# Local attention: masking two heads in a row and scaling their maxima in one operation

## The diff under test

In `l1f_vector`, both heads' masked maxima are computed one after the other at the even step, and one operation scales the two pairs of maxima (128x4 instead of 128x2 elements). What an even step held after its masking comes after both heads' masking now. In `l1f_scalar`, the exponentials of a head wait for its pair's count.

```diff
@@ l1f_vector, masked_max(n, h)
             out.then_inc(k.l_taken, 1)
-            dve.wait_ge(k.l_taken, H + 1 + FREE)
-            dve.scalar_tensor_tensor(k.l_nmax[:, h % 4, :], k.l_max[:, h % 4, :], -1.0, k.l_rnq[:, n % 2, :, h],
+
+        def largest(n, h):
+            H, s = i * (NB * LH) + (n * LH + h), slice(h % 4, h % 4 + 2)
+            dve.wait_ge(k.l_taken, H + 2 + FREE)
+            dve.scalar_tensor_tensor(k.l_nmax[:, s, :], k.l_max[:, s, :], -1.0,
+                                     k.l_rnq[:, n % 2, :, h:h + 2].rearrange("p t h -> p h t"),
                                      ALU.mult, ALU.mult).then_inc(k.l_max_ready, 1)
@@ l1f_vector, the step loop
-            if n < NB:
+            if n < NB and h % 2 == 0:
                 masked_max(n, h)
+                masked_max(n, h + 1)
+                largest(n, h)
@@ l1f_scalar, exps(n, h)
-            act.wait_ge(k.l_max_ready, H + 1)
+            act.wait_ge(k.l_max_ready, H // 2 + 1)
```

## What the kernel has to compute

```python
q, k, v = split(shift_tokens(x) @ Wqkv)
q = l2norm(q) * qs; k = l2norm(k) * ksc        # then the rotary tables: q*cos + rotate_half(q)*sin
sim = einsum('bhwie,bhwje->bhwij', bq, bk2) * 8.0   # windows of 32, each with the window before it
sim = where(mask, -big, sim)
attn = softmax(sim, -1)
out = einsum('bhwij,bhwje->bhwie', attn, bv2)
x = out @ Wo + x                                # then a gated feed-forward, also added to x
```

## The kernel as it stood

| | |
|---|---|
| median of three runs | 4036.47 us (4035.7 to 4042.62) |
| the profiled execution, its own time | 4046.65 us |
| its span in the profile | 4044.9 us |
| busy over the span: TensorE, VectorE, ScalarE, GpSimd | 82%, 54%, 52%, 15% |
| local attention layers: stretch | 1380 to 2940 us |
| busy in it: TensorE, VectorE, ScalarE, GpSimd | 1268.0, 936.0, 960.3, 481.6 us |
| granted TensorE clock in it, of full speed | 0.91 |

### One profiled run, no edit

One profiled execution on the slowest core, in us unless ns is written; L12 is line 12 of the kernel. 1 busy time (PEld: TensorE's weight loads), 2 busy tenths in 40 slices (PEclk: granted clock), 3 DMA queues, 4 the chain that ended last, 5 costly groups with the idle time before them and its releaser, 6 DMA issues.

```text
span 4044.9 us, 54754 instructions
## 1 busy us (share of the span) xinstructions
PE 3319.2 (82%) x20027; PEld 2126.4 (53%) x20027; DVE 2196.2 (54%) x5410; ACT 2096.8 (52%) x4342; POOL 623.7 (15%) x414
## 2 busy tenths in 40 slices
PE   6999999998766688787887887878858888278888
PEld 4666666665444355464664654645623333056665
DVE  3666666564333574664755646647546664733332
ACT  3545545453344365665674665656625666143333
POOL 1000000000000341432423414324211110000000
PEclk8999999998887798898988989989878998687788
DMA  2000000000000000000000000000012110000000
GB/s 59 13 7 9 13 7 13 7 7 12 26 17 9 28 1 22 7 17 12 1 17 12 1 19 9 17 14 1 1 23 34 27 26 1 14 19 3 3 1 27
DMA packets 41583, 55.59 MB, mean 14 GB/s; under 512 B 6652, under 2 KB 35080, under 8 KB 40424
## 3 DMA queue, kind: packets, MB, share of 16 engines
q1 hardware_dynamic: 41032, 51.64, 4.9%
q10 hardware_dynamic: 288, 0.46, 0.1%
HBM read 41.41 MB, written 0.52 MB: 10 GB/s over the span
## 4 chain that ended last, share of the span: by engine, by line
PE 37%; DVE 13%; ACT 11%; issue 6%; POOL 1%; SPq 0%; ACTq 0%; DMA 0%; DVEq 0%; POOLq 0%
PE psum L1975 3%; ACT shared L2415 3%; PE psum L1283 3%; PE psum L283 3%; PE psum L263 2%; DVE shared L2221 2%; PE psum L2017 2%; PE psum L2041 2%; ACT shared L2401 2%; PE psum L2053 2%; PE psum L1231 2%; PE psum L1996 2%; PE psum L2031 1%; PE psum L1242 1%; PE psum L273 1%
## 5 line engine op out<-in xcount | busy, mean ns | idle before, releaser
L2415 ACT ACTIVATE shared<-shared 128x128 f32<-128x128 f32 (+1 forms) x768 | 380.6, 498 | 113.7 <-DVE shared L2255 113.3
L1903 POOL TENSOR_TENSOR shared<-shared 128x1024 f32<-128x1024 f32 x96 | 225.7, 2351 | 1001.2 <-DVE shared L2221 1001.2
L2250 DVE CUSTOM_DVE_ANT_0 shared<-psum,const 128x128 f32<-128x128 f32 (+1 forms) x768 | 204.2, 303 | 295.9 <-PE psum L2033 279.6
L845 ACT ACTIVATE shared<-psum 128x512 f32<-128x512 f32 (+1 forms) x256 | 139.8, 546 | 370.0 <-PE psum L656 370.0
L2424 ACT ACTIVATE shared<-psum 128x384 f32<-128x384 f32 x384 | 186.0, 484 | 279.4 <-PE psum L2041 279.1
L742 DVE CUSTOM_DVE_ANT_0 shared<-psum,shared 128x1024 f32<-128x1024 f32 (+1 forms) x256 | 243.3, 987 | 130.3 <-PE psum L636 128.4
L1380 DVE TENSOR_REDUCE shared<-psum 128x1 f32<-128x1024 f32 (+1 forms) x256 | 243.4, 986 | 99.5 <-PE psum L1231 95.7
L1473 ACT ACTIVATE shared<-psum 128x512 f32<-128x512 f32 (+1 forms) x448 | 228.5, 568 | 96.8 <-PE psum L1242 96.4
L636 PE MATMUL psum<-shared 64*128 64x512 f32 (+1 forms) x1024 | 253.1, 532 | 12.7 <-DVE shared L735 11.7
L1975 PE MATMUL psum<-shared 128*128 128x512 f32 x384 | 229.1, 728 | 41.1 <-DVE shared L2221 34.8
L656 PE MATMUL psum<-ident,shared 128*128 128x128 f32 (+1 forms) x1664 | 243.7, 282 | 11.6 <-DVE shared L757 10.9
(11 more groups left out here) (326 smaller groups left out, 7151.2 us busy)
## 6 DMA issues: line engine op xcount, KB each, us to landing
shared<-in_lqkv SPq DMA_DIRECT2D x6, 1536.0 KB, 6.8
shared<-shared SPq DMA_DIRECT2D x366, 25.0 KB
shared<-in_w SPq DMA_DIRECT2D x32, 193.0 KB, 2.4
shared<-in_mask_i SPq DMA_DIRECT2D x4, 800.5 KB, 4.1
shared<-in_ctx SPq DMA_DIRECT2D x4, 768.0 KB
shared<-in_lwo SPq DMA_DIRECT2D x6, 512.0 KB, 4.1
shared<-in_w1e SPq DMA_DIRECT2D x18, 129.0 KB, 2.1
shared<-in_w2e SPq DMA_DIRECT2D x18, 128.0 KB, 2.2
```

Of the source, the lines that this page charges most:

```text
L1903: pool.tensor_tensor(k.qk_tok[:, x], k.rot1[:, x], k.rot2[:, x], ALU.add).then_inc(k.l_added, 1)
L2415: out = act.activation(k.l_probs[:, h % 4, o:o + w], k.l_masked[:, h % 4, c:c + w], ACT.Exp, bias=k.l_nmax[:, h % 4, t:t + 1], scale=k.l_r ...
```

## Timing with the edit

About level: a run takes 0.41% less time than it did.

The kernel with the change takes 4019.15 us (median of 15 runs, 4016.92 to 4025.48), the kernel before 4035.96 us beside it. The ratio is 0.9959, 95% interval [0.9951, 0.9968]: 16.8 us, or 0.4%, faster. Run once more beside the experiments, it gave 0.9962 [0.995, 0.9974].

The account below looks back on a forecast made before the run. The prediction took no engine as full in the six local attention layers: what counts is who waits in the hand-over between TensorE, VectorE and ScalarE. Its sum was 4036.5 - 30 + 6 = 4012 us, range 3972 to 4046.

Parts of the forecast that it names:

- VectorE would do some 90 us less: 60 of stalls, 31 of plain operations.: Scaling in the six local attention layers: 192 of 384 operations removed, 60 of 105 us of stall and 31 us plain.
- The second masking fills half of the stall.: Where an even head (2, 4, 8) stalls behind GpSimd's addition, the second head's masking, 0.57 us, fills half the stall.
- A third of VectorE's saving, 30 us, reaches the end.: ScalarE waits 113 us for the scaling, TensorE behind it has other work and two heads of lead; 30 us gained.
- Work put behind the second masking costs 6 us, at the rotation of step 10.: Rotation's second half, which the value projection awaits, moves 0.57 us later in 18 blocks: up to 10 us, counted 6.
- The way to the other side, exponentials starting late at pairs without a stall, 4050 us.: Without ScalarE backlog at five of eight pairs, exponentials start 0.57 us later, TensorE waits some 35 us: 4050; slower given 0.17.

## Afterwards

### Why the prediction landed in its range, and for the wrong reason

**The main cause of the gain is TensorE's granted clock, not the VectorE work saved.** In the attention layers TensorE ran at its lower clock (1.2 GHz) for 283 us before and 245 us after, of some 1,550. Stretches that ran at the full clock in both take the same time: a block of 16 heads 54.1 us before, 53.7 after, and over the four blocks of a layer the change is even 0.6 us behind. TensorE work whose result nobody uses, added to the old kernel in idle stretches, gained 0.39% (ratio 0.9961; the executions in two groups, 4010 to 4021 and 4031 to 4035 us, beside 4039.55 for the old kernel); the change gained 0.41% (0.9959). With that work in both, the change made 2 us of difference, with overlapping intervals.

*VectorE would do some 90 us less: 60 of stalls, 31 of plain operations.* Right: 82.5 us, of which 52 were stall. The stall is also what it was taken for: a scaling with both inputs in SBUF ends as GpSimd's addition ends. With one input moved to PSUM it took 161 ns in the mean instead of 437, and the old kernel became 1.5% faster.

*The second masking fills half of the stall.* The stalled scaling did get shorter, in the second block of a layer from 1.23 to 0.57 us at head 8 and from 1.96 to 1.51, a quarter, at heads 2 and 4. But its end did not move: it is the end of GpSimd's addition, which at head 2 starts 0.08 us after the rotation before it, and the sum of squares behind it starts 2.37 us after that rotation in both kernels. What comes behind the stall gained only the 0.65 us of the second head.

*A third of VectorE's saving, 30 us, reaches the end.* This is the step that failed. At the full clock 0.65 us came through at heads 2 and 3, 0.19 at heads 8 and 9, nothing at 4 and 5, in each of two blocks, and 0.3 in the first block: about 12 us over the layers, or a seventh. VectorE's idle time ahead of the masking rose by 74 us instead: it waits for TensorE's scores.

*Work put behind the second masking costs 6 us, at the rotation of step 10.* Right in place and size (0.46 us in each of two blocks of a layer and 0.1 in the first, 6 us in all), but it was not the only one. The first block, which has no output work of a block before it, loses another 1.1 us in three pairs, the fourth block 0.4: 9 us that the sum left out. Gain and loss at equal clock come to +3 us.

*The clock was not in the sum.* The rows of before showed 0.91 in the layers, and the forecast took the clock as given. It supplied the gain: about 16 us in the layers, from 12.5 us measured there and 3 us the other way at equal clock. The time, 4019 us, fell inside the range of 3972 to 4046 by that, which is luck.

*The way to the other side, exponentials starting late at pairs without a stall, 4050 us.* ScalarE's wait for the scaling fell, from 113 to 85 us. But the danger of a slower kernel was there: with two scalings in place of one, 0.14 us a block more at the full clock, the lower clock lasted 303 us and the gain was gone (0.9999).

What stays open is why this order leaves TensorE fewer falls. The lower clock went up in the first block of a layer (from 6.8 to 13.7 us in most layers) and down in the second and the fourth. Which idle stretch is followed by a fall changes from layer to layer in the old kernel and repeats from the second layer on in the new one; no run here shows what decides it. Nor is it shown why the work added to the old kernel cut the lower clock most in the fourth block (166 to 109 us), where none was added. It was also not shown how much of the difference behind the layers is the change's.

### What to carry to other kernels

Before a difference of half a per cent is put down to an order of work, compare stretches that ran at the same granted clock, and add up the time at the lower clock on both sides. An operation that stalls behind another engine, as the scaling behind GpSimd here, ends when that engine's operation ends: fill the stall and only the filling is won; take away the cause (here a second input in SBUF) and the whole stall is, 1.5% against 0.4%. Saved work on an engine that waits for another becomes waiting.

### What the runs showed of the hardware

- The time of one and the same program went with its mean granted clock, over a wider range than the change: 17 executions of the kernel before on one chip took from 4026.8 us at a mean clock of 0.898 to 4052.3 us at 0.890. On the other chip, where it was 0.892 to 0.896, they spread over 13 us without that order.
- In the old kernel's layers, 54 of 55 falls of TensorE's clock came in or soon behind an idle stretch of 0.9 to 3.1 us; but there are 131 such stretches, so most have no fall behind them. The old kernel with 2.4 us more TensorE work in each of three blocks of a layer had 194 us at the lower clock in place of 283. The Trainium skill, page TensorE: Matmul & The Clock Gate, Part 1, states that the gate has two levels and follows how busy TensorE has been of late. These traces agree on the levels, 0.5 and 1.0; that added work shortens the time at the lower one they show in the second and third blocks (69 us down to 14), not in the first (47 up to 71).
- Not every GpSimd operation holds up the scaling. Before the change, all 72 scalings that began during a 128x1024 addition of 2.35 us ended with it, after 1.13 to 1.97 us; all 72 that began during a 128x16 operation of 2.9 us took 0.16 to 0.17 us, as the one at 2064.78 us in the midst of 2064.25 to 2067.15.
- Reading the masking's accumulator out took 83 ns into SBUF and 142 ns into PSUM.
